# A decoder layer on one core: the first tile's transfers and scaling reordered, layer norm scaling on ScalarE in two stages, operands at multiples of 64 bytes

## What was changed

- First tile of attention: the transfers of the identity and the column constants and of the first weight chunk are issued before those of the two masks; the second tile of x is issued ahead of weight chunks 4 to 7 and no longer behind all of them. VectorE scales two quarters of the first tile and ScalarE the other two, after it has split two weight pieces.
- Cross attention and FFN: the scaling moves from VectorE to ScalarE, as `x * rstd + nmr`, with `nmr = -mean * rstd` made on GpSimd by two more small instructions a tile. Splits of the context on ScalarE and GpSimd and the statistics on VectorE change their places in the order.
- Every buffer of a stage is preceded by 32 bytes of padding where it would otherwise begin at an odd multiple of 32 bytes; a small new shared tensor (`nmr`) also shifts what lies behind it.

The diff, cut to its changed lines with a line around them (declarations of semaphores left out; HALF is 32; the padding stands in `sb` of all three stages):

```diff
@@ -151,6 +152,7 @@
         self.rstd, self.half, self.eps = sb("rstd", [P, SUB]), sb("half", [P, SUB]), sb("eps", [P, SUB])
+        self.nmr = sb("nmr", [P, SUB])
         self.x1_stored, self.x2_stored = (ctx.enter_context(nc.semaphore(n)) for n in ("x1_stored", "x2_stored"))
@@ -176,6 +178,11 @@
+    def even(self, ctx, name):
+
+        if -(-self.nc.sbuf_base // HALF) % 2:
+            ctx.enter_context(self.nc.sbuf_tensor(name, [P, HALF // 4], F32))
+
     def slot(self, name, dt, j, n=1):
@@ -188,6 +195,7 @@
         def sb(name, shape, dt=F32):
+            sh.even(ctx, "a_before_" + name)
             return ctx.enter_context(nc.sbuf_tensor("a_" + name, shape, dt))
@@ -197,7 +205,8 @@
         w_raw = {m: sh.slot(f"a_w{m}_raw", F32, 6 + 2 * j, 2) for j, m in enumerate(WM)}
-        wo_base = -(-nc.sbuf_base // 32) * 32
+        sh.even(ctx, "a_before_wo")
+        wo_base = -(-nc.sbuf_base // HALF) * HALF
         sb("wo", [P, 2, HC, C])
@@ -295,15 +304,24 @@
                 sp.dma_start(xin[:, s:s + 1, :], tile_of(x, 0)[:, s:s + 1, :]).then_inc(x0_in[s], 16)
-            for dst, src in ((id_sb[:, :], ident), (col[:, :, :], cols), (trem_sb[:, :], trem),
-                             (mask_sb[:, :], scanmask)):
-                sp.dma_start(dst, src).then_inc(consts_in, 16)
-            for n in range(4 * HC):
-                sp.dma_start(raw(n), piece(n)[0]).then_inc(chunks_in[group(n // 4)], 16)
+            def consts(*pairs):
+                for dst, src in pairs:
+                    sp.dma_start(dst, src).then_inc(consts_in, 16)
+
+            def weights(chunks):
+                for c in chunks:
+                    for n in range(4 * c, 4 * c + 4):
+                        sp.dma_start(raw(n), piece(n)[0]).then_inc(chunks_in[group(c)], 16)
+
+            consts((id_sb[:, :], ident), (col[:, :, :], cols))
+            weights(range(1))
+            consts((trem_sb[:, :], trem), (mask_sb[:, :], scanmask))
+            weights(range(1, 4))
+            sp.wait_ge(turned, KC)
+            sp.dma_start(xin[:, :, :], tile_of(x, 1)).then_inc(x_in, 16)
+            weights(range(4, HC))
             sp.dma_start(bo_sb[:, :], bo_b).then_inc(res_in, 16)
             sp.dma_start(xres[:, :, :], tile_of(x, 0)).then_inc(res_in, 16)
-            sp.wait_ge(turned, KC)
-            sp.dma_start(xin[:, :, :], tile_of(x, 1)).then_inc(x_in, 16)
@@ -515,13 +533,13 @@
-            for s in range(SUB):
+            split_high(0)
+            split_high(1)
+            for s in (2, 3):
                 normalise(0, s)
-            for n in range(4):
-                split_high(n)
             for k in range(KC):
                 xt_high(0, 0, k)
-            for n in range(4, 4 * AHEAD):
+            for n in range(2, 4 * AHEAD):
                 split_high(n)
@@ -676,13 +694,17 @@
+            dve.wait_ge(rstd_done, 1)
+            for s in (0, 1):
+                ve.tensor_scalar(xin[:, s, :], xin[:, s, :], mv[:, s, 0:1], rstd[:, s:s + 1],
+                                 ALU.subtract, ALU.mult).then_inc(normed, 1)
+            split_rest(0)
+            for k in range(KC):
+                xt_rest(0, 0, k)
             dve.wait_ge(consts_in, 16 * NCONST)
...
             ve.tensor_scalar(negw[:, :], col[:, 3, :], 0.0, -1.0, ALU.max, ALU.mult).then_inc(setup, 1)
-            split_rest(0)
-            for k in range(KC):
-                xt_rest(0, 0, k)
             split_rest(4)
@@ -1152,6 +1175,12 @@
+            def normalise(i, subs):
+                wait(act, rstd_done, i + 1)
+                for s in subs:
+                    sc.activation(xin[:, s, :], xin[:, s, :], ACT.Identity, bias=sh.nmr[:, s:s + 1],
+                                  scale=rstd[:, s:s + 1]).then_inc(normed, 1)
+
             def x_high(i, k):
@@ -1215,6 +1244,7 @@
                 fold_high(n)
+            normalise(0, range(SUB))
             for k in range(KC):
@@ -1224,6 +1254,7 @@
                 context_high2(0, c)
+            normalise(1, range(SUB))
             for k in range(KC):
@@ -1233,17 +1264,20 @@
                 if ahead:
+                    context_high(i + 1, 0)
+                    context_high(i + 1, 1)
                     q_high(i + 1, 0)
+                    context_high(i + 1, 2)
+                    context_high(i + 1, 3)
                     q_high(i + 1, 1)
                 probs_high(i, 0)
+                if ahead:
+                    normalise(i + 2, (0, 1))
                 probs_high(i, 1)
                 if ahead:
-                    context_high(i + 1, 0)
+                    normalise(i + 2, (2, 3))
                     q_high(i + 1, 2)
-                    context_high(i + 1, 1)
-                    context_high(i + 1, 2)
                     q_high(i + 1, 3)
-                    context_high(i + 1, 3)
                 for c in range(KC):
@@ -1339,12 +1373,6 @@
-            def normalise(i):
-                wait(dve, rstd_done, i + 1)
-                for s in range(SUB):
-                    ve.tensor_scalar(xin[:, s, :], xin[:, s, :], mv[:, s, 0:1], rstd[:, s:s + 1],
-                                     ALU.subtract, ALU.mult).then_inc(normed, 1)
-
             def row_products(i, subs=range(SUB)):
@@ -1391,7 +1419,6 @@
                 fold_rest(n)
-            normalise(0)
             row_products(0)
@@ -1406,7 +1433,6 @@
             q_rest(0, 3)
-            normalise(1)
             row_products(1, (0, 1))
@@ -1422,12 +1448,11 @@
                     move_rq(i + 1)
-                    statistics(i + 2, (0, 1))
+                    statistics(i + 2)
+                    dve.wait_ge(st_done, i * SUB + 3 * SUB)
                     q_rest(i + 1, 0)
-                    statistics(i + 2, (2, 3))
-                    dve.wait_ge(st_done, i * SUB + 3 * SUB)
+                    aggregate()
                     q_rest(i + 1, 1)
-                    aggregate()
                 inverse(i)
@@ -1436,8 +1461,6 @@
                     pc_rest(i, c)
-                    if c == 0 and ahead:
-                        normalise(i + 2)
                     if c == 1 and two_ahead:
@@ -1467,8 +1490,12 @@
                 gp.tensor_tensor(rstd[:, :], mv[:, :, 1], eps[:, :], ALU.add).then_inc(veps_done, 1)
+                gp.tensor_scalar(sh.nmr[:, :], mv[:, :, 0], -1.0, None, ALU.mult).then_inc(nmean_done, 1)
                 wait(pool, veps_done, i + 1)
-                gp.tensor_tensor(rstd[:, :], rstd[:, :], half[:, :], ALU.pow).then_inc(rstd_done, 1)
+                gp.tensor_tensor(rstd[:, :], rstd[:, :], half[:, :], ALU.pow).then_inc(rstd_made, 1)
+                wait(pool, nmean_done, i + 1)
+                wait(pool, rstd_made, i + 1)
+                gp.tensor_tensor(sh.nmr[:, :], sh.nmr[:, :], rstd[:, :], ALU.mult).then_inc(rstd_done, 1)
@@ -1506,9 +1533,11 @@
                 if not is_last(i):
+                    context_rest(i + 1, 0)
+                    context_rest(i + 1, 1)
                     rstd_of(i + 2)
-                    for k in range(KC):
-                        context_rest(i + 1, k)
+                    context_rest(i + 1, 2)
+                    context_rest(i + 1, 3)
                 add_bias(i)
@@ -1668,6 +1699,12 @@
+            def normalise(i):
+                wait(act, rstd_done, i)
+                for s in range(SUB):
+                    sc.activation(xin[:, s, :], xin[:, s, :], ACT.Identity, bias=sh.nmr[:, s:s + 1],
+                                  scale=rstd[:, s:s + 1]).then_inc(normed, 1)
+
             def leave(i, k):
@@ -1711,6 +1748,8 @@
                         first_reciprocal(i, s - 1)
+                    if s == 1 and not is_last(i):
+                        normalise(i + 1)
                 for c in range(KC):
@@ -1738,12 +1777,6 @@
-            def normalise(i):
-                wait(dve, rstd_done, i)
-                for s in range(SUB):
-                    ve.tensor_scalar(xin[:, s, :], xin[:, s, :], mv[:, s, 0:1], rstd[:, s:s + 1],
-                                     ALU.subtract, ALU.mult).then_inc(normed, 1)
-
             def mix(m, i, k):
@@ -1793,17 +1826,12 @@
                 mix("k", 0, k)
-            normalise(1)
...
                         cap(i, s)
-                    if s == 1 and ahead and not is_first(i):
-                        aggregate()
-                    if s == 2 and ahead and not is_first(i):
-                        normalise(i + 1)
                     if s >= 2:
@@ -1820,6 +1848,8 @@
                 residual(i)
+                if not isinstance(i, int) or i < NT - TAIL:
+                    aggregate()
@@ -1835,8 +1865,12 @@
                 gp.tensor_tensor(rstd[:, :], mv[:, :, 1], eps[:, :], ALU.add).then_inc(veps_done, 1)
+                gp.tensor_scalar(sh.nmr[:, :], mv[:, :, 0], -1.0, None, ALU.mult).then_inc(nmean_done, 1)
                 wait(pool, veps_done, i)
-                gp.tensor_tensor(rstd[:, :], rstd[:, :], half[:, :], ALU.pow).then_inc(rstd_done, 1)
```

(12 more changed lines are left out.)

## The computation

```python
def layernorm(x): return (x - mean(x)) / sqrt(var(x) + 1e-5)

# 1: time-mixing attention, inner width 1024
R, K, V = (mix(x, e) @ W.T + b for W, b, e in ...)        # mix: eps * previous + (1 - eps) * next position
e  = exp(clip(-relu(decay) * t_rem + K, -20, 10))
eu = exp(clip(U + K, -20, 10))
A  = shift(cumsum(e * V)) + eu * V
B  = shift(cumsum(e)) + eu
x  = x + (sigmoid(R) * A / B) @ Wo.T + bo

# 2: cross attention to ctx (16 x 256 x 512), with an added score matrix
Q, K, V = x @ Wq.T + bq, ctx @ Wk.T + bk, ctx @ Wv.T + bv
x = x + softmax((Q @ K.T + fside) / sqrt(32)) @ V @ Wo.T + bo

# 3: feed-forward (FFN) with receptance
xr, xk = (mu * x + (1 - mu) * x_prev for mu in (mu_r, mu_k))
x = x + sigmoid(xr @ Wr.T) * (relu(xk @ Wk.T) ** 2 @ Wv.T)
```

## The kernel as it stood

| quantity | value |
|---|---|
| time, median of 3 runs (lowest to highest) | 1416.93 us (1416.09 to 1420.04) |
| the profiled execution: its time, its span | 1417.16 us, 1415.1 us |
| mean granted TensorE clock | 0.993 |
| TensorE busy (matmuls) | 1348.3 us, 95% |
| VectorE busy | 1162.6 us, 82% |
| ScalarE busy | 771.1 us, 54% |
| GpSimd busy | 632.9 us, 45% |
| layer norm scaling on VectorE, cross attention (L1345) | 36 of 1372 ns |
| layer norm scaling on VectorE, FFN (L1744) | 28 of 1324 ns |
| layer norm scaling on ScalarE, attention (L453) | 32 of 804 ns |

### Profiler output for the unedited kernel

The page is one execution under the profiler, slowest core; times in us unless marked ns, Lnnn a source line. Parts: engine busy times, 40 slices in busy tenths (PEclk is TensorE's granted clock), DMA queues, the critical chain, the costliest instruction groups (busy, mean ns, idle before and its releaser), DMA issues. The chain is left out here.

```text
span 1415.1 us, 19299 instructions
## 1 busy us (share of the span) xinstructions
PE 1348.3 (95%) x6330; PEld 1102.4 (78%) x6330; DVE 1162.6 (82%) x1844; ACT 771.1 (54%) x1493; POOL 632.9 (45%) x526
## 2 busy tenths in 40 slices
PE   5799999999999999999999899999998899999998
PEld 4677788887888878888886788888887687777776
DVE  4999989889898898988988887776675978888874
ACT  5765666656666566666555334344434355555554
POOL 4564344443443434434346334444447344444552
PEclk9999999999999999999999999999999999999999
DMA  9000101001000010010140454444441202222212
GB/s 344 4 21 11 60 31 60 1 30 59 30 30 30 30 59 30 0 60 1 60 156 1 164 224 164 163 163 160 138 162 60 90 30 89 89 89 89 89 60 89
DMA packets 54539, 113.92 MB, mean 81 GB/s; under 512 B 2768, under 2 KB 7120, under 8 KB 52560
## 3 DMA queue, kind: packets, MB, share of 16 engines
q1 hardware_dynamic: 54480, 113.22, 22.6%
HBM read 88.05 MB, written 25.17 MB: 80 GB/s over the span
## 5 line engine op out<-in xcount | busy, mean ns | idle before, releaser
L793 POOL TENSOR_TENSOR a_ss<-a_ss,a_eu 128x512 f32<-128x512 f32 x64 | 82.6, 1291 | 285.1 <-DVE a_ss L609 285.1
L591 DVE SCALAR_TENSOR_TENSOR bank<-bank,k_or_row 128x510 f32<-128x510 f32 x192 | 132.5, 690 | 60.0 <-ACT k_or_row L473 59.3
L798 POOL TENSOR_TENSOR a_sv<-a_sv,a_euv 128x512 f32<-128x512 f32 x64 | 82.5, 1290 | 119.1 <-DVE a_sv L626 119.1
L473 ACT ACTIVATE k_or_row<-bank 128x512 f32<-128x512 f32 x192 | 113.8, 592 | 22.4 <-PE bank L81 18.6
L493 ACT ACTIVATE bank<-bank,a_nbr 128x510 f32<-128x510 f32 x64 | 42.2, 659 | 114.2 <-DVE bank L591 114.2
L380 PE MATMUL bank<-a_wo_hi,a_y_hi 128*128 128x512 f32 x256 | 103.7, 405 | 0.0
L380 PE MATMUL bank<-a_wo_hi,a_y_lo 128*128 128x512 f32 x256 | 100.4, 392 | 0.0
L380 PE MATMUL bank<-a_wo_lo,a_y_hi 128*128 128x512 f32 x256 | 100.2, 391 | 0.0
L802 POOL TENSOR_TENSOR a_y_lo<-a_yy,a_y_hi 128x512 fp32r<-128x512 f32 x64 | 85.2, 1331 | 2.0 <-ACT a_y_hi L516 2.0
L1480 POOL TENSOR_TENSOR b_cx_lo<-b_cx,b_cx_hi 128x512 fp32r<-128x512 f32 x32 | 40.5, 1299 | 99.1 <-ACT b_cx_hi L1172 99.1
L609 DVE TENSOR_TENSOR_SCAN a_ss<-a_mask,a_ee 128x514 f32<-128x514 f32 x64 | 78.6, 1229 | 2.2
(11 more groups left out here) (239 smaller groups left out, 4721.6 us busy)
## 6 DMA issues: line engine op xcount, KB each, us to landing
xres<-in_x SPq DMA_DIRECT2D x8, 1024.0 KB, 5.2
x_after_attention<-xres SPq DMA_DIRECT2D x8, 1024.0 KB, 4.3
xin<-x_after_attention SPq DMA_DIRECT2D x8, 1024.0 KB, 5.5
b_ct<-in_ctx_t SPq DMA_DIRECT2D x8, 1024.0 KB, 4.8
b_cx<-in_ctx SPq DMA_DIRECT2D x8, 1024.0 KB, 7.8
xres<-x_after_attention SPq DMA_DIRECT2D x8, 1024.0 KB, 5.6
x_after_cross<-xres SPq DMA_DIRECT2D x8, 1024.0 KB, 4.4
xin<-x_after_cross SPq DMA_DIRECT2D x8, 1024.0 KB, 5.5
```

The lines of the kernel that those rows point to most:

```text
L473: sc.activation(u3[:, :, 1:], ps[m][:, :, :], ACT.Copy, scale=MIX[m]).then_inc(left[m], 1)
L591: ve.scalar_tensor_tensor(out=ps[m][:, :, 0:T - 1], in0=ps[m][:, :, 1:T], scalar=1.0 - MIX[m], in1=u3[:, :, 0:T - 1], op0=ALU.mult, op1=AL ...
L793: gp.tensor_tensor(ss3[:, :, 0:T], ss3[:, :, 0:T], eu[:, :, :], ALU.add).then_inc(b_done, 1)
L798: gp.tensor_tensor(sv3[:, :, 0:T], sv3[:, :, 0:T], euv[:, :, :], ALU.add).then_inc(a_done, 1)
```

## Expected

TensorE, 95% busy, was taken to bound the kernel, so only fewer waits or faster matmuls help. First tile 10 + FFN 13 + cross attention 7 + alignment 12 = 42 us off 1417, so 1375 us, range 1361 to 1392.

## On the chip

The edit saved 1.7% of the run time.

The changed kernel takes 1393.07 us (median of 4 runs, 1391.1 to 1394.69) against 1416.76 us (1416.09 to 1420.04): a ratio of 0.9825, with a 95% interval of 0.9813 to 0.9837. That is 23.7 us less.

A forecast was written before the change was run, and what follows sets the result against it.

The forecast's parts named there:

- 12 us of alignment: Whole kernel: buffers off odd multiples of 32 bytes speed attention's, cross attention's and the FFN's matmuls; 12 us after discounting.
- 10 of the first tile: Attention's start: second tile's transfer ahead of the last four weight chunks removes nearly all of 8.6, 1.5 and 0.5 us.
- 7 of cross attention: Cross attention: TensorE's 8.5 us wait for the scaled tile mostly goes, some may come back elsewhere; 7 us.
- 13 of the FFN: FFN: scaling leaves VectorE's chain before the gate's cap; 12.3 us of TensorE waits, with slow matmuls 13 us.
- the discount: Alignment: 8 us from 1,152 matmuls plus 4 to 8 us from output, cross attention and FFN, lowered to 12 us.
- The slow matmuls: First tile: matmuls 0.42 us apart after TensorE's 8.6 us wait, where 0.23 is usual; 1.5 us to be saved.
- its 0.5 us: First tile: splitting the first scaling over two engines saves 0.5 us.
- the way to the other side: Cross attention: ScalarE hands q and probabilities over late, 4.5 us in each of eight tiles; ends at 1433 us, slower 0.02.

## Looking back

### Why the prediction was right or wrong

Forecast were 42 us less, so 1375 us with a range of 1361 to 1392; measured were 23.7 us less, so 1393.07 us, 1 us outside the range. The direction, given a chance of 0.96, was right. The forecast summed four parts: 12 us of alignment, 10 of the first tile, 7 of cross attention and 13 of the FFN. The first three came at about half their size or less.

**The main cause of the outcome is the FFN's scaling, moved from VectorE to ScalarE.** Forecast were 13 us. With this part alone undone the kernel takes 1409.13 us, which gives back 15 to 16 of the 23.7 us (the FFN takes 301.1 us again, against 286.4), and TensorE's wait for VectorE's cap of the gate, which empties a PSUM bank, returns from 1.1 to 12.4 us. The mechanism was as forecast: 5 us of scaling stood in VectorE's sequence ahead of emptying that bank. ScalarE, which had room there, does it in 2.92 us for four quarters and nobody waits for it.

**Alignment: the step that failed most.** The forecast took the slower matmuls from `a_xu`, the buffer of every second tile (397 ns against 389 from `a_xt`), for an effect of its start at an odd multiple of 32 bytes, and set 12 us for the whole alignment, 8 us of them before the discount for this buffer. With the alignment alone the kernel before gets 1.8 to 5.5 us faster (1413.88 against 1417.88 us), and the matmuls from that buffer still take a median of 396 ns. With the two buffers exchanged, tile for tile, the slower matmuls of the receptance projection went with the buffer (395 against 389 ns). So there the slowness belongs to the buffer's place, but 64 bytes are not what matters about it. What the alignment did give lies in other products: with the alignment alone the median of the FFN's value product with the weights' rests fell from 399 to 392 ns, that of the output product of attention from 392 to 389 ns. Part of it was lost elsewhere: the key projection from `a_xt` rose from 389 to 397 ns, while the receptance projection of the same tiles stayed at 389 ns, so the transposed tile's place alone does not set the pace either. What does stays open. A difference between two groups had been read as the effect of the one property that the diff spoke of.

**First tile: right mechanism, half the size.** Forecast were 10 us. The reordering alone gave 5.7 us by the medians (interval 4.5 to 8.5). The second tile's transfer no longer holds VectorE, but TensorE still waits 2.78 us and still runs slowly behind it. The rows of VectorE and of TensorE in the changed kernel:

```profile
29.91 1.48 DVE L598 TENSOR_TENSOR a_wk_lo<-a_wk_raw,a_wk_hi 128x512 fp32r<-128x512 f32 x1
...
31.32 2.46 DVE L674 BATCH_NORM_STATS2 stats<-xin 128x6 f32<-128x512 f32 x4
...
33.81 0.70 DVE L609 SCALAR_TENSOR_TENSOR bank<-bank,k_or_row 128x510 f32<-128x510 f32 x1
...
36.76 0.47 PE L80 MATMUL bank<-a_xt_hi,a_wk_hi 128*128 128x512 f32 x1 [2.78 <-DVE a_ee L615]
...
37.83 0.63 PE L80 MATMUL bank<-a_xt_hi,a_wk_hi 128*128 128x512 f32 x1
38.26 0.63 PE L81 MATMUL bank<-a_xt_lo,a_wk_hi 128*128 128x512 f32 x1
```

With the transfer in time, VectorE's own work of 1.48 + 2.46 us before it can mix the keys is what ends the wait. The wait had two causes one behind the other, and the forecast removed both with the first. The slow matmuls were not saved: six steps of 0.39 to 0.43 us follow the wait in the kernel before, seven follow it here. Nor did the start gain its 0.5 us: the first projection starts at 15.94 us, where it started at 15.55 us, for ScalarE now splits two weight pieces ahead of its two quarters and stood 7.91 us for their transfer.

**Cross attention: the wait was moved, not removed.** Forecast were 7 us. With this part undone the kernel takes 1396.71 us, so it is worth 3.6 us by the medians, all of it in the bridge, from attention's last projection to the first query projection (43.9 us against 47.9); the stage itself takes 315.9 us with the new order and 316.0 us with the old. In the steady tiles TensorE's wait of 1.20 us for the scaled tile became one of 1.22 us for the query. In the kernel before:

```profile
916.57 0.63 PE L1000 MATMUL bank<-ident_sb,xin 128*128 128x128 f32 x4 [1.20 <-DVE xin L1345]
```

In the changed kernel:

```profile
899.04 1.52 ACT L1181 ACTIVATE xin<-xin,nmr,rstd 128x512 f32<-128x512 f32 x2 [1.27 <-POOL nmr L1498]
...
902.36 1.24 ACT L1190 ACTIVATE b_q_hi<-bank,qb 128x512 fp32r<-128x512 f32 x2
903.06 1.41 DVE L1317 SCALAR_TENSOR_TENSOR b_q_lo<-bank,qb,b_q_hi 128x512 fp32r<-128x512 f32 x2 [1.29 <-ACT b_q_hi L1190]
...
903.95 0.36 PE L80 MATMUL bank<-b_pt_hi,b_cx_hi 128*128 128x256 f32 x1 [1.22 <-DVE b_q_lo L1317]
```

ScalarE waits for GpSimd's shift, scales 1.5 us, evicts a half of the probabilities, scales again, and only then evicts the query. When the scaling was put behind the query evictions instead, the time stayed at 1393.44 us and the wait moved on to the attended context, 1.55 us in nearly every tile. The forecast had named ScalarE's late hand-over as the way to the other side, at 4.5 us a tile; it came at 1.2 us a tile, enough to cancel the gain in the stage. The first tile adds a wait of its own: the first split of the context now stands ahead of the first query eviction, and it needs a transfer that has not landed:

```profile
817.40 1.15 ACT L1196 ACTIVATE b_ct_hi<-b_ct 128x512 fp32r<-128x512 f32 x2 [3.14 <-DMA b_ct<-in_ctx_t]
...
820.03 0.79 PE L80 MATMUL bank<-b_xt_hi,b_m_hi 128*128 128x512 f32 x1 [3.88 <-DVE b_q_lo L1317]
820.62 0.63 PE L81 MATMUL bank<-b_xt_lo,b_m_hi 128*128 128x512 f32 x1
821.05 0.63 PE L82 MATMUL bank<-b_xt_hi,b_m_lo 128*128 128x512 f32 x1
```

The wait at this place was 1.70 us before and is 3.88 us now, and eleven matmuls behind it start 0.43 us apart. Near the stage's end a wait of 1.92 us, 1.68 us before, now has eight such slow steps behind it, which it had not before. That is not the new order's doing: with the old order back in this stage a wait of 1.85 us at the same place has slow matmuls behind it too.

The parts measured singly, 15 to 16, 4.0, 5.7 and 3.6 us, come to 28 to 29 us, more than the 23.7 us of the whole. Each is uncertain by 2 to 3 us, but the traces show where about 5 us of it may lie: cross attention takes 310.7 us with the alignment alone, and 316.0 us in the kernel that has its old order and all the other changes. Nearly all of that is longer TensorE work (297.5 us busy against 292.5, at a granted clock of 0.99 against 1.00), not longer waits: more stretches of slow matmuls fall into the stage. Each trace is one execution, and why the slow stretches fall there was not settled.

### What to carry to other kernels

Moving work off the engine that releases the tightest resource pays only where the engine that takes it hands over nothing tight itself: the same move gave 15 us in the FFN and nothing in cross attention's steady tiles, so read the receiver's queue, row by row, before counting the giver's wait as gained. A wait put down to one late transfer may hide a second cause behind it; add up what the waiting engine still has to do once the transfer is in time. A few nanoseconds between two groups of matmuls are a fact, their cause is not: exchange the buffers before pricing a layout.

### What the runs showed of the hardware

The cadence of matmuls with 512 columns at the full clock depends on where the operands lie. In the kernel before, the receptance projection from `a_xt` went at 227 ns a matmul (nine steps from 238.16 to 240.20 us) and projections from `a_xu` at 234 ns (25 steps from 700.00 to 705.86 us), with weights in the same block. The Trainium skill, page "TensorE: Matmul & The Clock Gate", section "Back-to-back issue gap", has the gap of an isolated matmul at the full clock as N / 2.4 + 2.5 ns, by which 512 columns would take an estimated 216 ns; no stretch read here reached it, and the measured 227 and 234 ns decide.

A wait of 2.8 us already cost clock: behind it the changed kernel's matmuls start 0.43 us apart (37.40, 37.83, 38.26, 38.68 us), as behind the waits of 3.9 and 8.6 us. The granted clock was 0.95 in the stretch from 15.9 to 47.3 us, and 0.43 us is the lower level of 1.2 GHz for 512 columns (512 / 1.2 = 427 ns). The Trainium skill, the same page, section "What's actually happening", tells of a clock gate that falls to 1.2 GHz for an engine that was idle; the trace agrees in the two levels. The length of one wait does not decide, though. Near the end of cross attention a wait of 1.92 us has slow matmuls behind it in the changed kernel, and at the same place one of 3.40 us has none in the kernel with the alignment alone. The changed kernel:

```profile
1098.53 0.66 PE L1124 MATMUL bank<-b_l_hi,b_pc_hi 128*128 128x512 f32 x1 [1.92 <-DVE b_pc_lo L1309]
1098.99 0.63 PE L1124 MATMUL bank<-b_l_lo,b_pc_hi 128*128 128x512 f32 x1
1099.42 0.63 PE L1124 MATMUL bank<-b_l_hi,b_pc_lo 128*128 128x512 f32 x1
```

The kernel with the alignment alone:

```profile
1103.09 0.50 PE L1111 MATMUL bank<-b_l_hi,b_pc_hi 128*128 128x512 f32 x1 [3.40 <-DVE b_pc_lo L1285]
1103.43 0.39 PE L1111 MATMUL bank<-b_l_lo,b_pc_hi 128*128 128x512 f32 x1
1103.66 0.39 PE L1111 MATMUL bank<-b_l_hi,b_pc_lo 128*128 128x512 f32 x1
```

The same scaling by VectorE took 4.92 us for four quarters while GpSimd was splitting the context through nearly all of it, and 2.94 us where GpSimd was at work for the first 1.3 us only. The kernel before, VectorE:

```profile
787.49 4.92 DVE L1345 TENSOR_SCALAR xin<-xin,mv,rstd 128x512 f32<-128x512 f32 x4
...
811.12 2.94 DVE L1345 TENSOR_SCALAR xin<-xin,mv,rstd 128x512 f32<-128x512 f32 x4
```

and GpSimd:

```profile
787.99 5.55 POOL L1475 TENSOR_TENSOR b_ct_lo<-b_ct,b_ct_hi 128x512 fp32r<-128x512 f32 x4 [1.41 <-ACT b_ct_hi L1167]
...
809.88 2.52 POOL L1480 TENSOR_TENSOR b_cx_lo<-b_cx,b_cx_hi 128x512 fp32r<-128x512 f32 x2
```

On ScalarE the four took 2.92 us. The Trainium skill, page "SBUF — State Buffer", section "SBUF: two separate sides", has VectorE, for the instructions that use it, and GpSimd share one pair of SBUF ports that one of them locks, and ScalarE with ports of its own. The durations agree with that; no run here measured the port by itself.
